# A two-layer transformer kernel: FFN scalings moved between VectorE, ScalarE and GpSimd, and a ring of six expert groups instead of four

**Profiler page.** How to read it: one execution, slowest core, us unless ns; L and a number is a source line. 1 busy time by engine, 2 the same in 40 slices (tenths; PEclk the granted TensorE clock), 3 DMA queues, 4 the chain that set the end, 5 groups by cost and what they waited for, 6 DMA issues and landing times.

```text
span 488.0 us, 7395 instructions
## 1 busy us (share of the span) xinstructions
PE 369.3 (76%) x2511; PEld 260.6 (53%) x2511; DVE 302.9 (62%) x658; ACT 148.5 (30%) x276; POOL 187.7 (38%) x285
## 2 busy tenths in 40 slices
PE   4599943799897978534446688999959996876886
PEld 2576622577776857322324565777736563543555
DVE  3953558787888677898989775566544343323333
ACT  2373411202102045351523412443412323213220
POOL 2067299999999960330313011122241110110000
PEclk9999995999899997956565555999979999889989
DMA  8992001200000000499400000000017999999932
GB/s 187 277 257 77 15 0 3 70 0 0 0 1 0 1 1 1 134 287 259 127 1 1 0 0 24 23 21 21 0 55 207 315 280 294 262 287 255 272 85 87
DMA packets 43396, 51.08 MB, mean 105 GB/s; under 512 B 6257, under 2 KB 40977, under 8 KB 43153
## 3 DMA queue, kind: packets, MB, share of 16 engines
q1 hardware_dynamic: 41761, 47.17, 37.5%
q0 software_dynamic: 1616, 3.68, 2.8%
HBM read 48.73 MB, written 2.10 MB: 104 GB/s over the span
## 4 chain that ended last, share of the span: by engine, by line
PE 39%; DVE 20%; SPq 15%; issue 11%; POOL 5%; DMA 5%; ACT 4%; DVEq 1%; POOLq 0%
PE PS L895 5%; PE PS L656 5%; PE PS L854 4%; SPq L366 4%; SPq L363 4%; SPq L368 4%; PE PS L880 3%; PE PS L694 2%; PE PS L923 2%; DMA arena<-in_L_ffn_w_down 2%; PE PS L700 2%; SPq L330 2%; PE PS L643 2%; DVE arena L1324 2%; DMA arena<-in_L_xattn_W_qr 2%
## 5 line engine op out<-in xcount | busy, mean ns | idle before, releaser
L895 PE MATMUL PS<-arena 128*128 128x256 bf16 x432 | 57.0, 287 | 0.0
L895 PEld LDWEIGHTS PS<-arena 128*128 128x128 bf16 x432 | 44.6, 103 | 7.1 <-issue 0.4
L509 POOL DMA_INDIRECT arena<-xn_scratch,toki x17 | 17.1, 1005 | 75.1 <-PE PS L905 67.0
L466 POOL TENSOR_TENSOR rstd<-ve,cst 128x2 f32 (+1 forms) x12 | 9.3, 787 | 82.8 <-DVE ve L1199 82.8
L1570 DVE TENSOR_SCALAR arena<-PS,wslot 128x256 f32<-128x256 f32 x16 | 7.7, 484 | 49.1 <-PE PS L945 49.1
L923 PE MATMUL PS<-arena 128*32 128x352 f32 x256 | 24.5, 502 | 16.6 <-issue 9.4
L1283 DVE TENSOR_TENSOR arena<-PS,cst 128x512 f32<-128x512 f32 x32 | 21.8, 689 | 22.4 <-PE PS L643 20.3
L656 PE MATMUL PS<-arena 128*128 (+1 forms) x128 | 32.2, 409 | 0.0
L643 PE MATMUL PS<-arena 96*128 96x256 f32 x128 | 29.7, 384 | 1.4 <-ACT arena L1003 1.4
L791 PE MATMUL PS<-identb,arena 128*88 128x128 bf16 x64 | 8.4, 316 | 28.2 <-DVE arena L1444 28.2
L656 PEld LDWEIGHTS PS<-arena 128*128 128x128 f32 x128 | 26.5, 211 | 4.0
(11 more groups left out here) (269 smaller groups left out, 897.2 us busy)
## 6 DMA issues: line engine op xcount, KB each, us to landing
arena<-in_L_ffn_w_gate SPq DMA_DIRECT2D x16, 704.0 KB, 8.8
arena<-in_L_ffn_w_up SPq DMA_DIRECT2D x16, 704.0 KB, 10.8
arena<-in_L_ffn_w_down SPq DMA_DIRECT2D x16, 448.0 KB, 9.6
arena<-in_L_ffn_w_down SPq DMA_DIRECT2D x32, 128.0 KB, 10.0
arena<-in_L_xattn_W_o SPq DMA_DIRECT2D x1, 2048.0 KB, 17.8
xn_scratch<-xnb SPq DMA_DIRECT2D x4, 256.0 KB, 2.1
out<-x SPq DMA_DIRECT2D x4, 256.0 KB, 2.5
arena<-in_L_xattn_W_uq SPq DMA_DIRECT2D x1, 768.0 KB, 8.6
```

The lines of the kernel that those rows point to most:

```text
L895: ins = mm(PS[:, n * D:(n + 1) * D], DT[:, u, n * P:(n + 1) * P], ysp[:, u, q, :], start=False, stop=False, skip_group_check=True)
```

**Starting point.**

| what | us |
|---|---|
| median of 3 runs | 492.59 |
| lowest, highest | 489.55, 492.75 |
| the profiled execution, its time | 489.82 |
| its span in the profile | 488.0 |
| PE, DVE, ACT, POOL busy | 369.3, 302.9, 148.5, 187.7 |

**Reference program.**

```python
x = x + xattn0(layernorm(x), ctx, seg, W...)     # 16 heads, 64 keys a batch
x = x + ffn0(layernorm(x), w_gate, w_up, w_down, up_index, down_index)
x = x + xattn1(layernorm(x), ctx, mask)          # one head, no weights
x = x + moe1(layernorm(x), gate_w, w_gate, w_up, w_down, shared...)

def ffn0(x, ...):                                # x: 1024 x 256, I = 704
    qx, sx = fp8(x / row_scale(x)), row_scale(x) # scale: largest magnitude / 448, by token
    g, u = (qlinear(qx, sx, w) for w in (w_gate, w_up))   # fp8 weights with a scale by row
    t = silu(g) * u
    qt, st = fp8(t / row_scale(t)), row_scale(t)
    return qlinear(qt, st, w_down)

def moe1(x, ...):                                # 64 experts, top 6, at most 32 tokens each, I = 176
    g, u = buf @ w_gate[e], buf @ w_up[e]        # buf: the tokens of expert e
    return combine((silu(g) * u) @ w_down[e]) + shared_expert(x)
```

**Patch.** The division of the quantised values by their scale moves from DVE to ACT (a scaled copy beside the magnitude), the up products are scaled by token and row in one DVE step straight from PSUM, and the tokens are quantised from x minus its mean without the factor rstd, which goes into their scale. Rounding the tokens of batch b+2 moves to the end of the pass. The FFN's weights and scratch tensors get addresses in two tensors, slot4 and slot5, which become slots of the ring when they are dead. The loops over expert groups are written out, sixteen groups in a row, because six slots don't divide sixteen.

```diff
+SLOTS = 6
...
+        slot4 = sb("slot4", [P, B * SK // P * D + D + 2 * I1 + KD * I1 + J1 * D // 2])
+        slot5 = sb("slot5", [P, 2 * KD * I1 // 2 + J1 * D // 2 + 2 * I1 + 2 * D])
...
+        homes = [take(GW) for _ in range(RING)] + [slot4[:, 0:GW], slot5[:, 0:GW]]
...
@@ sync: loads of the expert groups
-                for r in range(RING):
-                    load_group(r, r)
+                for g in range(SLOTS - 1):
+                    load_group(g, g)
+                sp.wait_ge(on("b_x"), NT)
+                load_group(SLOTS - 1, SLOTS - 1)
...
-                with sp.Fori(1, NG // RING) as it:
-                    for r in range(RING):
-                        sp.wait_ge(on("e_dn"), it * RING + (r + 1 - RING))
-                        load_group(it * RING + r, r)
+                for g in range(SLOTS, NG):
+                    sp.wait_ge(on("e_dn"), g - SLOTS + 1)
+                    load_group(g, g % SLOTS)
@@ gpsimd
-            def scale_up(b):
-                for t in range(TB):
-                    po.wait_ge(on("b_us"), b * TB + (t + 1))
-                    po.tensor_tensor(us[:, t], us[:, t], fu_row[:, :], ALU.mult).then_inc(on("b_uw"), 1)
@@ tensor: the experts (scalar and vector are written out in the same way)
-                with pe.Fori(0, NG // RING) as it:
-                    for r in range(RING):
-                        g = it * RING + r
-                        u = r % 2
+                for g in range(NG):
+                    r, u, slot = g % RING, g % 2, g % SLOTS
...
@@ scalar
+                def token_scaled(b):
+                    act.wait_ge(on("b_xq"), b + 1)
+                    for t in range(TB):
+                        fn(qmag[:, t], qn[:, t], ACT.Abs, scale=x_invr[:, t:t + 1])
+                        fn(qsc[:, t], qn[:, t], ACT.Copy, scale=x_inv[:, t:t + 1]).then_inc(on("b_xm"), 1)
-                def up_products(b):
-                    for t in range(TB):
-                        act.wait_ge(on("b_gup"), b * TB + (t + 1))
-                        act.wait_ge(on("b_t"), b * TB + 1)
-                        fn(us[:, t], PS[:, 1536 * t + I1:1536 * t + 2 * I1], ACT.Copy, scale=scale_of(b)[:, t:t + 1]).then_inc(on("b_us"), 1)
...
-                        fn(tmag[:, t], gs[:, t], ACT.Abs, scale=RND).then_inc(on("b_tm"), 1)
+                        fn(tmag[:, t], gs[:, t], ACT.Abs, scale=t_invr[:, t:t + 1])
+                        fn(us[:, t], gs[:, t], ACT.Copy, scale=t_inv[:, t:t + 1]).then_inc(on("b_tm"), 1)
@@ vector
+            def token_range(b):
...
+                    ins = stt(qn[:, t], x[:, ds(n, 1), :].squeeze(1), mv[:, ds(n, 1), 0:1].squeeze(2), up_used[:, :],
+                              ALU.subtract, ALU.mult)
...
+                ts(x_invr, x_inv, RND, None, ALU.mult).then_inc(on("b_xq"), 1)
+                v.wait_ge(on("rstd1"), b + 1)
+                link(tt(scale_of(b), scale_of(b), rstd[:, ds(b * TB, TB)], ALU.mult))
...
                         stt(gs[:, t], PS[:, 1536 * t:1536 * t + I1], scale_of(b)[:, t:t + 1], fg_row[:, :], ALU.mult, ALU.mult).then_inc(on("b_gs"), 1)
+                        stt(us[:, t], PS[:, 1536 * t + I1:1536 * t + 2 * I1], scale_of(b)[:, t:t + 1], fu_row[:, :], ALU.mult, ALU.mult
+                            ).then_inc(on("b_us"), 1)
...
-                    for t in range(TB):
-                        ts(gs[:, t], gs[:, t], t_inv[:, t:t + 1], None, ALU.mult).then_inc(on("b_tq"), 1)
+                        ts(t_invr[:, one], t_inv[:, one], RND, None, ALU.mult).then_inc(on("b_tq"), 1)
...
                     if ahead > 1:
-                        quantise(b + 2)
+                        token_range(b + 2)
...
                     spread(b, 2)
+                    if ahead > 1:
+                        token_grid(b + 2)
```

More of the change, by code:

```diff
@@ L145, in mega_kernel, with part @@
         xT = sb("xT", [P, KD, S])
-        ctx_sb = sb("ctx_sb", [P, B * SK // P, D])
+        GW = 2 * KD * GE * IE + GE * D + GE // 2 * D
+        slot4 = sb("slot4", [P, B * SK // P * D + D + 2 * I1 + KD * I1 + J1 * D // 2])
+        slot5 = sb("slot5", [P, 2 * KD * I1 // 2 + J1 * D // 2 + 2 * I1 + 2 * D])
+        def part(of, lo, n, parts=P):
+            return of[0:parts, lo:lo + n]
+        ctx_sb = part(slot4, 0, B * SK // P * D).rearrange("p (n d) -> p n d", d=D)
         ctx64 = sb("ctx64", [SK, B, D])
         ctxT = sb("ctxT", [P, KD, B * SK])
[L150 to L157, removed]
+        fgT = part(slot5, 0, I1).bitcast(BF16).rearrange("p (k i) -> p k i", k=KD)
+        fuT = part(slot5, I1, I1).bitcast(BF16).rearrange("p (k i) -> p k i", k=KD)
+        fdT = part(slot5, 2 * I1, J1 * D // 2, C1).bitcast(BF16).rearrange("p (j n) -> p j n", j=J1)
+        at5 = 2 * I1 + J1 * D // 2
+        fg_row = part(slot5, at5, I1)
+        fu_row = part(slot5, at5 + I1, I1)
+        fd_row = part(slot5, at5 + 2 * I1, D)
+        up_used = part(slot5, at5 + 2 * I1 + D, D)
+        dn_used = part(slot4, B * SK // P * D, I1)
         raw = sb("raw", [P, J1 * D])
-        raw_dn = sb("raw_dn", [P, KD * I1])
+        raw_dn = part(slot4, B * SK // P * D + I1, KD * I1)
         mag = sb("mag", [P, J1 * D])
-        qraw = sb("qraw", [P, J1 * D], BF16)
-        upi = sb("upi", [P, D], I32)
-        dni = sb("dni", [P, I1], I32)
+        at4 = B * SK // P * D + I1 + KD * I1
+        qraw = part(slot4, at4, J1 * D // 2).bitcast(BF16)
+        upi = part(slot4, at4 + J1 * D // 2, D).bitcast(I32)
+        dni = part(slot4, at4 + J1 * D // 2 + D, I1).bitcast(I32)
         didx = sb("didx", [C1, J1], I32)
@@ L235, in mega_kernel @@
         qT = take_raw(KD * S // 2).bitcast(BF16).rearrange("p (k t) -> p k t", k=KD)
+        qsc = take_raw(TB * D).rearrange("p (t d) -> p t d", t=TB)
         top[0] = 0
@@ L245, in mega_kernel @@
         st = take(8)
-        inv = take(8)
+        inv = take(16)
+        x_inv, x_invr, t_inv, t_invr = (inv[:, (2 + i) * TB:(3 + i) * TB] for i in range(4))
         gs = take(TB * I1).rearrange("p (t i) -> p t i", t=TB)
@@ L263, in mega_kernel @@
         bc_top = top[0]
-        ring_gu = take(RING * KD * GE * 2 * IE).rearrange("p (r a j k i) -> p r a j k i", r=RING, k=KD, j=GE, a=2)
-        ring_da = take(RING * GE * D, IA).rearrange("p (r j n) -> p r j n", r=RING, j=GE)
-        ring_db = take(RING * GE // 2 * D).rearrange("p (r j n) -> p r j n", r=RING, j=GE // 2)
+        homes = [take(GW) for _ in range(RING)] + [slot4[:, 0:GW], slot5[:, 0:GW]]
+        GU = 2 * KD * GE * IE
+        ring_gu = [h[:, 0:GU].rearrange("p (a j k i) -> p a j k i", k=KD, j=GE, a=2) for h in homes]
+        ring_da = [h[0:IA, GU:GU + GE * D].rearrange("p (j n) -> p j n", j=GE) for h in homes]
+        ring_db = [h[:, GU + GE * D:GW].rearrange("p (j n) -> p j n", j=GE // 2) for h in homes]
         sgu = take(KD * 2 * IS).rearrange("p (a k i) -> p a k i", k=KD, a=2)
@@ L337, in _ @@
             sp.dma_start(cst[:, mid:NC], const_d[:, mid:NC]).then_inc(on("iota_in"), 16)
-            for name in ("a_PTp", "a_op", "a_x", "b_gs", "b_qTp", "b_t", "b_tTp", "b_tb",
+            for name in ("a_PTp", "a_op", "a_x", "b_gs", "b_us", "b_qTp", "b_t", "b_tTp", "b_tb",
                          "b_yp", "d_acc", "d_kept", "d_posp", "d_shTp", "d_shd", "e_add", "e_h", "e_mid",
@@ L362, in load_group @@
                 for a, w in enumerate((eg_d, eu_d)):
[L363 to L366, removed]
+                    sp.dma_start(ring_gu[r][:, a].rearrange("p j k i -> p j (k i)"),
+                                 w[g * GE:(g + 1) * GE, :, :].rearrange("j (p k) i -> p j (k i)", p=P)).then_inc(sem, 16)
+                w = ed_d[g * GE:(g + 1) * GE, :, :]
+                sp.dma_start(ring_da[r], w[:, 0:IA, :].rearrange("j p n -> p j n")).then_inc(sem, 16)
                 for h in range(2):
-                    sp.dma_start(ring_db[h * IB:(h + 1) * IB, r],
+                    sp.dma_start(ring_db[r][h * IB:(h + 1) * IB],
                                  w[:, IA:IE, :].rearrange("(i h) p n -> h p i n", h=2)[h]).then_inc(sem, 16)
             if stop == "D":
-                for r in range(RING):
-                    load_group(r, r)
+                for g in range(SLOTS - 1):
+                    load_group(g, g)
+                sp.wait_ge(on("b_x"), NT)
+                load_group(SLOTS - 1, SLOTS - 1)
                 with sp.Fori(0, B) as b:
@@ L466, in inverse_root @@
                 po.tensor_tensor(rstd[:, ds(b * TB, TB)], ve[:, ds(b * TB, TB)], c("mhalf"), ALU.pow).then_inc(on(f"rstd{s}"), 1)
-            def scale_up(b):
-                for t in range(TB):
-                    po.wait_ge(on("b_us"), b * TB + (t + 1))
-                    po.tensor_tensor(us[:, t], us[:, t], fu_row[:, :], ALU.mult).then_inc(on("b_uw"), 1)
             for s in range(1, "ABCD".index(stop) + 1):
[L475 to L484, removed]
+                with po.Fori(0, B) as b:
+                    inverse_root(b, s)
                 po.wait_ge(on(f"rstd{s}"), B)
@@ L745, in inner @@
```

(164 more changed lines are left out.)

**Effect.** New time over old: 0.9576, so faster.

| | before | after |
|---|---|---|
| median, us | 491.07 (4 runs, 488.85 to 492.75) | 468.01 (4 runs, 466.15 to 470.44) |
| profiled execution, its span | 489.82, 488.0 | 466.15, 464.4 |
| DVE, ACT, POOL busy | 302.9, 148.5, 187.7 | 295.1, 149.2, 170.6 |

The ratio is 0.9576, with a 95% interval of 0.9524 to 0.9627: 23 us less, and faster without doubt.

A forecast was written before the change was run, and what follows sets the result against it. DVE was taken to bound the FFN and the weight loads the expert stage. From 492.6 us, minus 6.5 for the FFN and 16.6 for the experts, it forecast 469.5 us, between 462 and 477.

The forecast's parts named there:

- The expert part: Expert stage: two more groups loaded ahead, so group 14 is released two loads earlier, 2 x 8.3 = 16.6 us gained.
- the FFN's total: FFN: about 2 us in each of two loop passes, 1.5 in the third batch, 1 at the start: 6.5 us gained.
- One step: Expert stage, from group 14 on: PE runs through as before; no separate gain or loss given.
- the loads would still be the limit: Expert stage: PE's own pace would give 443.9, before the new 449.2 us, so loads remain the limit and the gain isn't cut.
- The strongest way to slower: Unrolled expert loop: each of 16 groups waits 3 us for code, FFN gives only 5, about 519 us; slower overall 0.03.
- the up scaling on DVE: FFN: DVE takes over the up scaling from POOL as two more passes like the gate's, plus 1.8 us.
- divisions and normalising that leave DVE: FFN: two divisions go to ACT and the normalise is folded into one product, an estimated minus 1.2 us.
- The first term: FFN: with POOL's product gone, DVE's two bf16 rounding passes fall from 4.51 to about 1.8 us, minus 2.7.
- Batch 2: FFN, the third batch, after the two loop passes: a gain of 1.5 us.
- The start of the FFN: FFN, at its start: a gain of 1 us.

**Why the prediction was right, and in which steps it was not.**

The prediction said 469.5 us, 6.5 of the gain from the FFN and 16.6 from the experts. Measured were 468.0, and from the traces 6.8 from the FFN and 17.5 from the expert stage with its end (0.6 were lost ahead of both). The expert part was right in mechanism and size. That the FFN's total was right is luck: its terms missed by up to 3.7 us, and the misses cancelled.

**The main cause: two expert groups fewer follow on the saturated DMA engines.** The prediction put a group's 2,112 KB at 8.3 us from the 261 GB/s of a saturated stretch, and took two of them off the start of the fifteenth group. The start of that group fell from 103.71 to 86.45 us after the first, by 17.3. With four slots kept in the changed kernel the distance was 103.77, with five 95.73, so each load taken off the queue gave 8.0 and 9.3 us; the ring of six alone, on the old FFN, took the kernel from 491.6 to 477.7 us. Single traces differ by 2 us here: three of kernels with four slots show 103.71, 103.77 and 105.82 us, three with six slots 86.45, 88.45 and 88.89, in the mean 16.5 less. The size was right because it was taken at the group that a late load held up last, with the time of a load and not with PE's 5.76 us a group: with four slots kept, groups 7 to 14 waited for their loads and started 8.74 us apart, so 8.3 was a little low. One step failed without harm: behind that group PE was to run through as before, but group 15 also waited, for 1.39 us, where it had not before.

**That the loads would still be the limit, close to PE's pace,** held too. After the change PE runs twelve groups without a gap at 5.73 us, and the last three groups wait 4.9 us together. With the loads of the last two groups left out as well, the time fell from 468.7 to 460.2 us on one chip and the last group came 6.2 us earlier, not 17.

**The code of the written-out loops showed no cost.** The strongest way to slower was that PE would wait 3 us in each group for its straight-line code, 519 us in all. With four slots and the loops written out the fifteenth group came 103.77 us after the first, against 103.71 with loops. The queue of instruction transfers moved 0.25 MB instead of 0.16 MB in the whole kernel; six of its 15 transfers moved between 363 and 449 us of the changed kernel's trace, while its DMA engines were saturated, and PE was busy for all of the first 63 us of this. The Trainium skill (Runtime: NRT & Kernel Launch, Instruction fetch mechanics) says that an engine's code arrives in blocks of 16 KiB, in order, while the block before runs, and that a taken branch breaks this when its target lies outside the blocks at hand; the trace agrees for the straight code, and the loops of this kernel showed no cost either.

**In the FFN the sum was right by luck and its terms were not right.** For a loop pass the prediction took 2.7 us off for the two bf16 passes that POOL's product slowed, added 1.8 for the up scaling on DVE, and took 1.2 off for divisions and normalising that leave DVE: 2.1 us. Measured were 3.8 and 2.7 in the two passes. The first term, which came out at 2.7, is all of it. With nothing but POOL's product left out of the kernel before, the bf16 pass fell from 1,944 to 888 ns in the mean of all eight and the loop passes took 19.10 and 18.88 us; with the whole change both take 18.97. So the rest of the rearrangement is neutral in the pass, where the prediction had it cost 0.6: what leaves DVE pays for doing POOL's product there. The first pass gave more since the same conflict had also stretched one plain product of DVE there, from 0.88 to 1.77 us, which the prediction had not read. Batch 2 gave 1.9 us, predicted 1.5. The last batch, for which the prediction had no term, gave 1.0: DVE now finishes its first tile before the second, and PE's down product starts 9.2 us after the batch's first product instead of 10.3.

The trace before shows how the two engines meet, here at the start of the FFN (start, length in us):

```profile
201.60 0.95 DVE L1373 SCALAR_TENSOR_TENSOR arena<-PS,arena,fg_row 128x704 f32<-128x704 f32 x1 [1.13 <-ACT arena L1070]
201.63 3.32 POOL L472 TENSOR_TENSOR arena<-arena,fu_row 128x704 f32<-128x704 f32 x2 [0.28 <-ACT arena L1070]
...
203.93 1.77 DVE L1430 TENSOR_TENSOR arena<-arena 128x704 f32<-128x704 f32 x1 [0.27 <-ACT arena L1074]
...
206.54 0.88 DVE L1430 TENSOR_TENSOR arena<-arena 128x704 f32<-128x704 f32 x1
```

DVE's gate scaling (L1373), which reads one operand from PSUM, ran beside POOL's product in its usual 0.95 us. But DVE's operations on two SBUF tensors, the product here (L1430) and the two bf16 passes of 2.24 and 2.35 us in each of the first three batches, all ended 0.74 to 0.75 us after the POOL instruction beside which they had started. The Trainium skill (SBUF — State Buffer, Who interferes with whom) states it in this way: a DVE instruction with two SBUF inputs reads the second through an interface that it shares with GpSimd, and whoever issues first holds it to its end; one with a single SBUF input is not touched, as long as it runs in none of DVE's modes that use both of its ports. The trace agrees on both forms, with 0.95 us for the gate scaling and 1.77 to 2.35 for the others.

**The start of the FFN was wrong in sign.** The prediction had it gain 1 us; up to the first product of batch 0 it lost 2.7. For the first two batches nothing runs between DVE's scale and its rounding, so DVE stood idle while ACT did four passes of some 0.5 us each, magnitude and scaled copy, instead of one 0.43 us magnitude: the residual addition behind it came 10.46 us after ACT's table load instead of 9.03, which is 1.4 of the 2.7 us. In the loop the same wait is filled by the projection's end and the statistics. The rest is largely the clock of TensorE. PE had stood idle for 2.72 us, and its first gate and up products took 4.22 us, most of it at a granted clock of 0.50 (1.2 GHz), where the kernel before had them in 2.56 at 1.00 (2.4 GHz). In one run of the changed kernel, with two late loads left out, PE had paused for only 1.03 us, they took 2.55 us at 1.00, and the batch's first product came 1.1 us sooner. First the change, then that run (start, length in us; in brackets the idle time before):

```profile
201.30 4.22 PE L751 MATMUL PS<-slot,raw 128*128 128x512 bf16 x16 [2.72 <-DVE x L1337]
```

```profile
201.69 2.55 PE L751 MATMUL PS<-slot,raw 128*128 128x512 bf16 x16 [1.03 <-DVE x L1337]
```

What decides it is not settled. The kernel before paused for 2.64 us in front of these products and kept 1.00; with only POOL's product left out of it, it paused for the same 2.64 us and ran them mostly at 0.50, in 4.00 us.

**What to carry to other kernels.**

In a stage fed by saturated DMA engines, every transfer that can be moved into an idle stage by storage that is dead by then was worth its full transfer time here, 7 to 9 us a group, until the compute engine's own pace was reached. Take the gain at the last group that a late load holds up, and compare with the groups that follow each other without waits. A helper product on GpSimd is not free for VectorE: look for vector instructions with two SBUF inputs whose duration has doubled beside it, and price doing the product on VectorE, which may cost less than the wait (1.8 us here against 2.7 to 3.6). Moving a step to another engine adds a wait for it: the pipelined loop had work to fill it, and its prologue had not and lost 1.4 us.

**What the runs showed of the hardware that was not expected.**

- A DVE pass over two 128x704 fp32 SBUF tensors takes 0.89 us alone and 1.77 to 2.35 us beside a GpSimd product, which itself takes 1.7 to 2.3 us. The pair of bf16 passes and the pair of POOL products ran almost as if in turn: 4.5 us for work that takes DVE 1.8 alone.
- Sixteen groups of straight-line code on three engines, fetched while the DMA engines were saturated, showed no cost against the loops: 103.77 against 103.71 us up to the fifteenth group, where two traces of one kernel differ by 2 us.
- The distance from group 0 to group 14 of the same kernel differed between two executions by 2.0 us (86.45 and 88.45), while both loop passes of the FFN took 18.97 us in each. Why is not shown.
- PE's first FFN products took 2.56 us at a granted clock of 1.00 in one execution and 4.00 mostly at 0.50 in another, after the same code and the same pause of 2.64 us.
